# Four transformer blocks on one core: new instruction orders and PSUM banks, and a written-out start for the first six periods

## The chip, the core and the metric

The kernel runs on one core of a Trainium2 chip. TensorE (PE) multiplies, VectorE (DVE), ScalarE (ACT) and GpSimd (POOL) work on tiles in on-chip memory, and SyncE (SP) issues nearly all DMAs into one queue. Each engine runs its own instructions strictly in the order in which they are written, and semaphores tie the engines together. The metric is the device time of one execution in microseconds (us).

## The reference

Sixteen sequences of 128 tokens and 144 channels pass through four blocks (layers 0 to 3) that differ in details. Layer 3 stands for all; layer 1 uses RMS norms, layer 2 layer norms with weights, and only layers 1 and 3 normalise q and k:

```python
mod = silu(c) @ w_ada + b_ada
sh_msa, sc_msa, g_msa, sh_mlp, sc_mlp, g_mlp = split(mod, 6)
xn = ln(x) * (1 + sc_msa) + sh_msa
q, k, v = (xn @ w_qkv + b_qkv).reshape(B, N, 3, 16, 9)
q, k = ln(q) * qn_g + qn_b, ln(k) * kn_g + kn_b
attn = softmax(einsum('bqhd,bkhd->bhqk', q, k) * 9 ** -0.5)
x = x + g_msa * (einsum('bhqk,bkhd->bqhd', attn, v) @ w_proj + b_proj)
xn2 = ln(x) * (1 + sc_mlp) + sh_mlp
x = x + g_mlp * (gelu(xn2 @ w1 + b1) @ w2 + b2)
```

## The kernel before, in words

The work is numbered by batch b = 0 to 63 (16 sequences in each of four layers) and by pair p = 0 to 31 (two batches). x stays on chip. One batch goes through these steps, each a small function that does nothing when its number is out of range:

- DVE `modulate1`, `modulate2` (L1119, L1131) make the modulated rows hs. POOL `split1` to `split4` (L1459 to L1477) split their last 16 channels into bf16 parts. In layers 1 and 3 POOL's `scale1` and `shift1` lie between.
- PE `hT` transposes (L613, L614), ACT `copy_hA`, `copy_hB` fetch the result, PE `qkv_mm` multiplies (L631, L632).
- ACT `copy_v` and `first_part` (L878), DVE `remainder` (L1146), ACT `second_part` (L886) and POOL `third_part` (L1508) write q and k in three bf16 parts into `stack`. In layers 1 and 3 the norm of q and k (DVE from `square_sums` to `normalised`, POOL `gain`, `bias`) comes first.
- SP `stack_rows` (L335) transposes `stack` by DMA into qkT. PE `query_scores` (L645) makes scores in four banks, DVE `maxima` (L1247) takes the maximum of each row, POOL `max1` to `max4` split it, PE `mT_tr` (L655) and ACT `copy_mT` turn it, and SP `maxima_rows` (L345, two DMAs) writes it as three rows into qkT. `key_scores` (L668) then gives the scores less their maximum, transposed. ACT `exps` (L900) follows, and PE `values` (L685).
- ACT `copy_oT`, PE `ob`, DVE `sums` and `divided`, PE `oT_tr`, ACT `copy_otA` and `copy_otB`, PE `proj` (L721, L722), DVE `gate` (L1278) and POOL `add1` end the attention.

A pair then goes on: DVE statistics, POOL `root2`, DVE `modulate2_1`, `modulate2_2`, POOL `split2_1` to `split2_4`, PE `h2T`, PE `fc1` (L754, L755; chunks 0 to 4 in the banks F_BANK), ACT `gelu` 0 to 2 (L952), PE `fc2` (L768, into W_BANK), DVE `gate2` (L1328) and `add2` (L1335). The same pair's next layer starts eight pairs later from the statistics taken there (`stats1` to `root1`).

Every engine has one loop over periods t = 0 to 39. A period does one pair's worth of every step, each for a batch or pair that lies a fixed number behind t: a software pipeline. At the start most calls find their number out of range, so the first periods are the same order with holes. On PE every write into a PSUM bank is preceded by a wait (`s01_after`, `k01_after`, `f0_after` and so on) for the engine that read the bank's last contents. Those lists follow from the order and from the table of banks.

SP loads in between: `load_mod` (L247) spreads 432 KB of modulation values for one pair and one half block, `load_ws` (L275) fetches 414.6 KB of weights that DVE splits in four steps (`split_weights`), and `first_loads(t)` holds the loads of layer 0 and of layer 1's weights.

## Time and profile before

| | before |
|---|---|
| median of 3 runs | 606.71 us (604.11 to 608.62) |
| profiled execution, own time | 605.08 us |
| its span | 603.3 us |
| PE busy | 546.8 us (91%) |
| DVE busy | 471.7 us (78%) |
| ACT busy | 455.8 us (76%) |
| POOL busy | 394.2 us (65%) |
| mean granted PE clock | 0.948 of full |

The span runs from the first to the last instruction, and the own time adds 1.8 us around it. Busy shares are means over stages with different limits, so the rows further below are read by stretch.

### The profile page before, as it was taken

Reading aid. Unit: us, or ns where it says so; the run is one execution under the profiler, and the core shown is the slowest. Engines: PE = TensorE matmul, PEld = TensorE weight load, DVE = VectorE, ACT = ScalarE, POOL = GpSimd, SP = SyncE. Lnnn points to the kernel's source line nnn. Section 1 sums busy time; section 2 is a strip of 40 time slices with the busy share of each in tenths; the row PEclk is TensorE's granted clock in tenths of the full one; section 3 lists DMA queues with packets and bytes.
Section 4 is the critical chain, followed back from the end, with each engine's and each line's share of the span. In section 5 each row is a group of like instructions: output and inputs, shape, how many; then the busy total and the mean of one; then the engine's idle time right before and its main releaser. Section 6 shows DMA issues by size and latency. Waiting matters only on the chain.

```text
span 603.3 us, 19683 instructions
## 1 busy us (share of the span) xinstructions
PE 546.8 (91%) x6304; PEld 380.6 (63%) x6304; DVE 471.7 (78%) x1447; ACT 455.8 (76%) x1127; POOL 394.2 (65%) x1100
## 2 busy tenths in 40 slices
PE   6456689999999999999999999999999999999987
PEld 1123346677767766667676677777667666666765
DVE  2645556777999999999888888887989999989531
ACT  1024447878989998889788888878888988888764
POOL 3243334557677778777766655566888899997542
PEclk7855877999999999999999999999999999999999
DMA  8845487775554475384544455495344333333210
GB/s 228 278 61 128 109 180 181 171 176 145 150 114 114 131 133 131 99 209 122 126 117 110 111 131 133 133 194 137 108 122 108 97 90 81 74 72 82 49 32 30
DMA packets 162554, 75.35 MB, mean 125 GB/s; under 512 B 138634, under 2 KB 160266, under 8 KB 162454
## 3 DMA queue, kind: packets, MB, share of 16 engines
q1 hardware_dynamic: 160630, 71.92, 49.2%
q10 hardware_dynamic: 1824, 2.19, 1.2%
q8 instruction: 53, 0.87, 0.6%
q14 instruction: 47, 0.39, 0.2%
HBM read 38.34 MB, written 1.40 MB: 66 GB/s over the span
## 4 chain that ended last, share of the span: by engine, by line
PE 30%; DVE 27%; POOL 15%; issue 12%; DMA 9%; ACT 4%; SPq 1%; DVEq 1%; POOLq 0%; ACTq 0%
DVE mx L1247 11%; DMA qkT<-stack 6%; PE bank L768 5%; PE bank L685 5%; PE bank L631 3%; PE bank L754 3%; PE bank L645 2%; PE bank L668 2%; PE bank L721 2%; DVE stack L1239 1%; POOL x L1549 1%; POOL qy L1493 1%; PE bank L613 1%; POOL bs L1477 1%; POOL qy L1499 1%
## 5 line engine op out<-in xcount | busy, mean ns | idle before, releaser
L1247 DVE TENSOR_REDUCE mx<-bank 128x4 f32<-128x512 f32 x256 | 161.1, 680 | 16.1 <-PE bank L645 16.1
L900 ACT ACTIVATE e<-bank 128x512 f32<-128x512 f32 x256 | 146.7, 602 | 14.4 <-PE bank L668 13.6
L1508 POOL TENSOR_TENSOR stack<-rem,stack 128x144 bf16<-128x144 f32 x128 | 57.2, 458 | 73.7 <-ACT stack L886 73.7
L768 PE MATMUL bank<-w,gT 128*128 128x144 f32 (+1 forms) x640 | 103.0, 293 | 0.6 <-DVE mx L1247 0.6
L754 PE MATMUL bank<-h2A,wa 128*128 128x256 f32 x320 | 97.4, 394 | 6.5 <-DVE mx L1247 4.6
L768 PEld LDWEIGHTS bank<-w,gT 128*128 128x128 f32 (+1 forms) x640 | 86.5, 190 | 12.7 <-DVE mx L1247 8.8
L685 PE MATMUL bank<-e,v 128*32 128x128 f32 x2048 | 84.3, 283 | 4.0 <-ACT e L900 2.4
L685 PEld LDWEIGHTS bank<-e,v 128*32 128x32 f32 x2048 | 50.0, 110 | 34.4 <-issue 24.7
L631 PE MATMUL bank<-wa,hA 128*128 128x432 f32 x128 | 67.8, 614 | 3.3 <-DVE rem L1146 1.9
L754 PEld LDWEIGHTS bank<-h2A,wa 128*128 128x128 f32 x320 | 48.3, 189 | 21.9 <-DVE mx L1247 10.0
L886 ACT CAST stack<-rem 128x576 bf16<-128x576 f32 x64 | 49.0, 766 | 8.6 <-DVE rem L1146 7.0
L952 ACT ACTIVATE gT<-bank 128x512 f32<-128x512 f32 (+1 forms) x96 | 49.7, 520 | 5.5 <-PE bank L755 5.2
L645 PE MATMUL bank<-qkT 60*128 60x128 bf16 x1024 | 44.4, 226 | 9.4 <-DMA qkT<-stack 9.4
L668 PE MATMUL bank<-qkT 63*128 63x128 bf16 x1024 | 46.3, 221 | 5.1 <-issue 3.1
L645 PEld LDWEIGHTS bank<-qkT 60*128 60x128 bf16 x1024 | 31.4, 98 | 28.2 <-issue 13.7
L907 ACT COPY oT<-bank 128x256 f32<-128x256 f32 x64 | 23.8, 372 | 30.4 <-PE bank L685 30.4
L668 PEld LDWEIGHTS bank<-qkT 63*128 63x128 bf16 x1024 | 29.9, 95 | 24.4 <-issue 18.5
L755 PE MATMUL bank<-h2B,ws 99*128 99x256 bf16 x160 | 43.8, 274 | 0.0
L1459 POOL TENSOR_TENSOR bs<-hs,zeros 128x48 bf16<-128x48 f32 x64 | 18.8, 293 | 37.2 <-DVE hs L1131 35.7
L1278 DVE TENSOR_TENSOR gated<-bank,mod 128x144 f32<-128x144 f32 x64 | 19.4, 303 | 28.7 <-PE bank L722 28.7
L936 ACT ACT_TABLE_LOAD x32 | 41.1, 1283 | 0.6
L940 ACT ACT_TABLE_LOAD x31 | 39.8, 1283 | 0.6
(143 smaller groups left out, 1289.2 us busy)
## 6 DMA issues: line engine op xcount, KB each, us to landing
mod<-mod_scratch SPq DMA_DIRECT2D x60, 432.0 KB, 4.0
wa<-in_wcat SPq DMA_DIRECT2D x4, 576.0 KB, 5.9
qkT<-mT SPq DMA_DIRECT2D x128, 6.0 KB
mod<-in_wcat SPq DMA_DIRECT2D x4, 432.0 KB, 6.8
mod<-mod_scratch ACTq DMA_DIRECT2D x4, 432.0 KB, 6.0
ws_raw<-in_wlast SPq DMA_DIRECT2D x4, 414.6 KB
w<-in_w2cat SPq DMA_DIRECT2D x4, 360.0 KB, 6.3
out_x<-x SPq DMA_DIRECT2D x8, 144.0 KB, 1.9
```

What stands on the lines that cost most here:

```text
L631: pe.matmul(dst, hA[:, par, :], wa[:, w, QKV:QKV + 3 * C], start=True, stop=False)
L645: mm = pe.matmul(bank[S_BANK[par][2 * h + half]][:, a * T:(a + 1) * T], qT[r, u, i, :], kT[r, u, i, :], start=True, stop=True)
L668: mm = pe.matmul(bank[K_BANK[par][2 * h + half]][:, a * T:(a + 1) * T], kT[r, u, i, :], qT[r, u, i, :], start=True, stop=True)
L685: mm = pe.matmul(bank[AV_BANK[par]][VW * a:VW * (a + 1), h * T:(h + 1) * T], v_flat[:, at_head:at_head + VW], e[:, par, g * GRP + a, :], s ...
L754: pe.matmul(dst, wa[:, w, cols], h2A[:, par, :], start=True, stop=False)
L755: pe.matmul(dst, ws[:, w, cols], h2B[:, par, :], start=False, stop=True).then_inc(fc1_pe[c], 1)
L768: mm = pe.matmul(bank[W_BANK][:, u * C:(u + 1) * C], gT[0:k, par, c, u * T:(u + 1) * T], w2[0:k, w, c, :], start=(c == 0), stop=(c == FC - 1))
L886: act.copy(dst, src).then_inc(x2_rdy, 1)
L900: act.activation(e[:, par, g * GRP:(g + 1) * GRP, :], bank[K_BANK[par][g]][:], ACT.Exp, scale=float(D) ** -0.5).then_inc(e_rdy[g], 1)
L952: act.activation(gT[0:m, p % 2, cs, :], bank[F_BANK[k]][0:m, 0:width], ACT.Gelu_apprx_tanh if p < 2 * PAIRS else ACT.Gelu).then_inc(gelu_r ...
L1247: dve.tensor_reduce(mx[:, par, g * GRP:(g + 1) * GRP], bank[S_BANK[par][g]][:].rearrange("p (h k) -> p h k", k=T), AX_X, ALU.max).then_inc ...
L1508: pool.tensor_tensor(slots[:, of, k, 0:D], heads(rem[:, par, :])[:, of, :], slots[:, of, 3, 0:D], ALU.subtract).then_inc((x3q_rdy, x3k_rdy ...
```

## The change

Three things change, and no arithmetic does.

First, the loops now run from t = 6 to 38, and what stood in the periods before is written out call by call for each engine and for SP's queue: 12 `hT`, 11 `qkv_mm`, 8 `query_scores`, 7 `key_scores`, 6 `values` and the first pair's MLP, in an order that is not periodic. The numbers shift by one (`hT(2 * t)` for `hT(2 * t - 2)`), so 33 loop periods stand where 33 stood.

Second, the order inside a period changes. On PE the two halves of `key_scores(2t-5)` are adjacent, then `ob` and `proj`; `hT(2t)` moves ahead of `values(2t-5, 0)`; the halves of `key_scores(2t-4)` swap. On DVE `gate2` comes before `modulate1(2t+1)` and `first_slots` moves to the period's end. On POOL the splits for `hT(2t)` come before the work on maxima. In SP's queue `next_mod2` is first of its period, ahead of `stack_rows(2t-3)`, where it stood behind `maxima_rows`.

Third, the banks are dealt out anew, and with them PE's waits.

```diff
-WS_AT = (0, 3, 12, 20)
-WA_AT = 24
+WS_AT = (0, 2, 11, 19)
+WA_AT = 23
...
-S_BANK = (6, 2, 3, 5), (4, 7, 3, 2)
-K_BANK = (3, 2, 7, 5), (3, 4, 5, 6)
-T2_BANK, W_BANK = 6, 4
-F_BANK = 5, 6, 7
+S_BANK = (4, 2, 5, 3), (4, 7, 3, 2)
+K_BANK = (2, 7, 6, 3), (6, 4, 2, 5)
+T2_BANK, W_BANK = 7, 5
+F_BANK = 5, 6, 5
...
             def s23_after(b):
                 if b % 2 == 0:
-                    after((k0_read, b - 2), (s2_read, b - 1), (oT_read, b - 4), (k0_read, b - 3),
-                          (s2_read, b - 2))
+                    after((w_read, b // 2 - 4), (f2_read, b // 2 - 4), (f0_read, b // 2 - 4), (mT_read, b - 2),
+                          (k3_read, b - 3), (s2_read, b - 2))
...
             def f2_after(p):
-                after((s1_read, 2 * p + 7), (ob_read, 2 * p + 4), (av_read, 2 * p + 4), (k2_read, 2 * p + 4),
-                      (f2_read, p - 1))
+                after((f0_read, p), (mT_read, 2 * p + 6), (k3_read, 2 * p + 5), (s2_read, 2 * p + 6),
+                      (w_read, p - 1), (f2_read, p - 1))
             def w_after(p):
-                after((s0_read, 2 * p + 7), (av_read, 2 * p + 5), (k1_read, 2 * p + 5), (w_read, p - 1))
+                after((f2_read, p), (f0_read, p), (mT_read, 2 * p + 6), (k3_read, 2 * p + 5),
+                      (s2_read, 2 * p + 6), (w_read, p - 1))
...
-            for t in range(NP + 8):
-                copy_otA(2 * t - 9)
...
+            copy_hA(0)
+            copy_hB(0)
+            first_part(0)
+            copy_v(0)
+            copy_hA(1)
+            copy_hB(1)
+            copy_hB(2)
+            second_part(0)
...
+            for t in range(6, NP + 7):
+                copy_hB(2 * t - 1)
```

DVE at the start of the first block, before. The last row of the conditioning (m_sb) is first, and the three rows from BN_STATS to var are the statistics of four batches:

```order
L1019 TENSOR_TENSOR m_sb<-bank,shb 128x144
L1119 SCALAR_TENSOR_TENSOR hs<-x,mv,mod 128x144
L1065 BN_STATS st<-x 128x6 x4
L1069 BN_AGGR mv<-st 128x2 x4
L1072 TENSOR_SCALAR var<-mv 128x4
L1119 SCALAR_TENSOR_TENSOR hs<-x,mv,mod 128x144
L1131 SCALAR_TENSOR_TENSOR hs<-hs,rstd,mod 128x144 x2
```

The same place now (L1302, L1306 and L1309 are the statistics, L1356 is `modulate1`, L1368 is `modulate2`):

```order
L1256 TENSOR_TENSOR m_sb<-bank,shb 128x144
L1302 BN_STATS st<-x 128x6 x4
L1306 BN_AGGR mv<-st 128x2 x4
L1309 TENSOR_SCALAR var<-mv 128x4
L1302 BN_STATS st<-x 128x6 x4
L1306 BN_AGGR mv<-st 128x2 x4
L1309 TENSOR_SCALAR var<-mv 128x4
L1302 BN_STATS st<-x 128x6 x4
L1306 BN_AGGR mv<-st 128x2 x4
L1309 TENSOR_SCALAR var<-mv 128x4
L1356 SCALAR_TENSOR_TENSOR hs<-x,mv,mod 128x144
L1368 SCALAR_TENSOR_TENSOR hs<-hs,rstd,mod 128x144
```

All three remaining sets of statistics moved ahead of the first `modulate1`; they stood one by one between the first periods.

SP's queue from the last setup transfer on, before (DMA_TRANSPOSE is `stack_rows`, L345 `maxima_rows`, L247 `load_mod`, L275 `load_ws`, and wa a layer-1 weight):

```order
L271 DMA mod_scratch<-m_sb 16x432 x6
L275 DMA ws_raw<-in_wlast 99x1072
L335 DMA_TRANSPOSE qkT<-stack 128x16x128
L247 DMA mod<-mod_scratch 128x2x432 x2
L335 DMA_TRANSPOSE qkT<-stack 128x16x128
L345 DMA qkT<-mT 3x8x128 x2
L335 DMA_TRANSPOSE qkT<-stack 128x16x128
L345 DMA qkT<-mT 3x8x128 x2
L247 DMA mod<-mod_scratch 128x2x432 x2
L335 DMA_TRANSPOSE qkT<-stack 128x16x128
```

And now:

```order
L271 DMA mod_scratch<-m_sb 16x432 x6
L335 DMA_TRANSPOSE qkT<-stack 128x16x128
L275 DMA ws_raw<-in_wlast 99x1072
L335 DMA_TRANSPOSE qkT<-stack 128x16x128
L345 DMA qkT<-mT 3x8x128 x2
L335 DMA_TRANSPOSE qkT<-stack 128x16x128
L345 DMA qkT<-mT 3x8x128 x2
L247 DMA mod<-mod_scratch 128x2x432 x2
L335 DMA_TRANSPOSE qkT<-stack 128x16x128
```

The load of ws moved behind the first transposition, and the first two modulation loads from behind the first transposition to behind the third.

PE in a loop period, from the last `fc1` chunk to the first `fc2`, with bank numbers, before:

```order
L754 MATMUL bank7<-h2A,wa 128x256
L755 MATMUL bank7<-h2B,ws 128x256
L631 MATMUL bank0<-wa,hA 128x432
L632 MATMUL bank0<-ws,hB 128x432
L768 MATMUL bank4<-w2,gT 128x144 x3
```

And now:

```order
L780 MATMUL bank5<-h2A,wa 128x256
L781 MATMUL bank5<-h2B,ws 128x256
L657 MATMUL bank0<-wa,hA 128x432
L658 MATMUL bank0<-ws,hB 128x432
L794 MATMUL bank5<-w2,gT 128x144 x3
```

The order is the same, but chunk 4 and `fc2` now share bank 5 with chunks 0 and 1, so chunk 4 follows `gelu` 0, `fc2` follows `gelu` 2, and the next period's `query_scores(2t-4, 1)`, also in bank 5, follows `gate2`.

## Rows read from the trace of the kernel before

**Rows 1.** The page, part 1: busy us, share of the span, instructions.
```profile
PE 546.8 (91%) x6304; PEld 380.6 (63%) x6304; DVE 471.7 (78%) x1447; ACT 455.8 (76%) x1127; POOL 394.2 (65%) x1100
```

**Rows 2.** Stretches: length, busy PE, PEld, DVE, ACT, POOL, granted clock, DMA share, GB/s.
```profile
64.00:82.00 18.00, 12.98 (x158) 7.72 (x156) 10.23 (x25) 9.22 (x28) 7.12 (x21) 0.81 0.41 95
82.00:99.00 17.00, 13.98 (x153) 8.20 (x148) 10.96 (x31) 8.43 (x27) 7.48 (x26) 0.70 0.77 158
...
124.50:539.70 415.20, 401.46 (x4888) 288.61 (x4889) 369.16 (x1148) 356.46 (x886) 311.78 (x872) 1.00 0.50 123
539.70:603.30 63.60, 55.56 (x621) 42.65 (x615) 32.72 (x97) 44.83 (x97) 31.99 (x81) 0.99 0.21 53
```

**Rows 3.** The same view for the fill, from the first transposition's landing on.
```profile
43.77:111.20 67.43, 54.06 (x567) 32.90 (x571) 41.73 (x104) 36.70 (x99) 26.57 (x88) 0.73 0.65 144
```

**Rows 4.** DVE in order of time (start us, us, instruction) around the first modulate1.
```profile
23.49 0.30 DVE L1019 TENSOR_TENSOR m_sb<-bank,shb 128x144 f32<-128x144 f32 x1
24.07 0.37 DVE L1119 SCALAR_TENSOR_TENSOR hs<-x,mv,mod 128x144 f32<-128x144 f32 x1 [0.29 <-DMA mod<-mod_scratch]
...
25.74 0.17 DVE L1072 TENSOR_SCALAR var<-mv 128x4 f32<-128x4 f32 x1
```

**Rows 5.** ACT in order of time: the first batch's first_part.
```profile
35.70 0.44 ACT L878 CAST stack<-bank 128x288 bf16<-128x288 f32 x1
```

**Rows 6.** SP's queue in order of time (time to issue, not to land).
```profile
38.48 3.04 SPq L335 DMA_TRANSPOSE qkT<-stack  x1
41.58 1.07 SPq L247 DMA_DIRECT2D mod<-mod_scratch  x2
...
111.79 0.46 SPq L253 DMA_DIRECT2D w<-in_w2cat  x1
...
113.76 4.54 SPq L335 DMA_TRANSPOSE qkT<-stack  x1
```

**Rows 7.** PE in order of time; in brackets the idle time before and its releaser.
```profile
28.49 0.45 PE L613 MATMUL bank<-idf,hs 128*128 128x128 f32 x1 [6.90 <-POOL bs L1477]
...
31.28 0.57 PE L632 MATMUL bank<-ws,hB 99*128 99x432 bf16 x1
...
49.95 1.03 PE L645 MATMUL bank<-qkT 60*128 60x128 bf16 x16 [1.37 <-DMA qkT<-stack]
...
77.77 1.81 PE L631 MATMUL bank<-wa,hA 128*128 128x432 f32 x2
...
106.36 0.89 PE L631 MATMUL bank<-wa,hA 128*128 128x432 f32 x2
```

**Rows 8.** DMA issues from 111.5 to 114 us: KB each, us to landing.
```profile
w<-in_w2cat SPq DMA_DIRECT2D x1, 360.0 KB, 6.8
qkT<-stack SPq DMA_TRANSPOSE x1, 6.7
```

**Rows 9.** DMA issues of the whole span: KB each, median us to landing.
```profile
mod<-mod_scratch SPq DMA_DIRECT2D x60, 432.0 KB, 4.0
...
qkT<-stack SPq DMA_TRANSPOSE x64, 3.7
```

**Rows 10.** Who PE waited for, 205.9 to 274.6 us (layer 1): total, times, longest.
```profile
PE bank L613 <- POOL bs L1477: 1.0, 3, 0.4
```

**Rows 11.** The same from 437.6 to 539.7 us (layer 3).
```profile
PE bank L754 <- DVE mx L1247: 3.5, 6, 0.8
```

**Rows 12.** PE in order of time, layer 2: end of fc2, even and odd query_scores.
```profile
325.50 0.66 PE L768 MATMUL bank<-w,gT 128*128 128x144 f32 x4
...
326.67 0.70 PE L645 MATMUL bank<-qkT 60*128 60x128 bf16 x16
...
335.23 0.62 PE L645 MATMUL bank<-qkT 60*128 60x128 bf16 x16
```

**Rows 13.** DVE in the same period: modulate1, then gate2.
```profile
326.38 0.90 DVE L1119 SCALAR_TENSOR_TENSOR hs<-x,mv,mod 128x144 f32<-128x144 f32 x1
327.20 0.45 DVE L1328 TENSOR_TENSOR gated<-bank,mod 128x288 f32<-128x288 f32 x1
```

More of the change, by code:

```diff
@@ new lines, in _ @@
+            query_scores(2, 1)
+            query_scores(2, 0)
+            values(0, 1)
+            key_scores(1, 0)
+            key_scores(1, 1)
+            ob(0)
+            values(1, 0)
+            mT_tr(2)
+            values(1, 1)
+            oT_tr(0)
+            query_scores(3, 0)
+            proj(0)
+            hT(6)
+            query_scores(3, 1)
+            hT(7)
+            ob(1)
+            key_scores(2, 0)
+            qkv_mm(6)
+            mT_tr(3)
+            key_scores(2, 1)
@@ new lines, in _ @@
+            values(2, 0)
+            query_scores(4, 0)
+            query_scores(4, 1)
+            values(2, 1)
+            oT_tr(1)
+            ob(2)
+            key_scores(3, 0)
+            key_scores(3, 1)
+            proj(1)
+            hT(8)
+            values(3, 0)
+            mT_tr(4)
+            oT_tr(2)
+            values(3, 1)
+            proj(2)
+            query_scores(5, 0)
+            ob(3)
+            query_scores(5, 1)
+            qkv_mm(7)
+            key_scores(4, 0)
@@ new lines, in _ @@
+            qkv_mm(8)
+            hT(9)
+            mT_tr(5)
+            key_scores(4, 1)
+            values(4, 0)
+            query_scores(6, 0)
+            query_scores(6, 1)
+            values(4, 1)
+            oT_tr(3)
+            qkv_mm(9)
+            ob(4)
+            key_scores(5, 0)
+            key_scores(5, 1)
+            proj(3)
+            hT(10)
+            values(5, 0)
+            h2T(0)
+            oT_tr(4)
+            values(5, 1)
+            proj(4)
+            mT_tr(6)
@@ new lines, in _ @@
+            copy_oT(4)
+            exps(5, 0)
+            exps(5, 1)
+            exps(5, 2)
+            second_part(8)
+            exps(5, 3)
+            copy_h2A(0)
+            copy_hB(10)
+            copy_otA(4)
+            copy_otB(4)
+            copy_hA(10)
+            copy_h2B(0)
+            copy_oT(5)
+            copy_mT(6)
+            gelu_table(0)
+            gelu(0, 0)
+            copy_v(9)
+            first_part(9)
+            gelu(0, 1)
+            gelu(0, 2)
+            exp_table(0)
@@ new lines, in _ @@
+            modulate2(5)
+            modulate2(6)
+            first_slots(2)
+            maxima(0, 3)
+            maxima(0, 2)
+            maxima(0, 1)
+            maxima(0, 0)
+            remainder(2)
+            remainder(3)
+            maxima(1, 3)
+            maxima(1, 0)
+            maxima(1, 2)
+            maxima(1, 1)
+            first_slots(3)
+            modulate1(7)
+            modulate2(7)
+            maxima(2, 2)
+            maxima(2, 0)
+            maxima(2, 1)
+            maxima(2, 3)
@@ new lines, in _ @@
+            sums(0)
+            split_weights(1, 0)
+            divided(0)
+            remainder(4)
+            first_slots(4)
+            remainder(5)
+            first_slots(5)
+            maxima(3, 1)
+            gate(0)
+            maxima(3, 0)
+            maxima(3, 3)
+            maxima(3, 2)
+            sums(1)
+            modulate1(8)
+            modulate1(9)
+            divided(1)
+            split_weights(1, 1)
+            modulate2(8)
+            modulate2(9)
+            maxima(4, 1)
@@ new lines, in _ @@
+            divided(3)
+            first_slots(7)
+            modulate1(10)
+            modulate1(11)
+            modulate2(10)
+            modulate2_1(0, 1)
+            modulate2_1(0, 0)
+            modulate2(11)
+            modulate2_2(0, 1)
+            modulate2_2(0, 0)
+            maxima(6, 0)
+            maxima(6, 3)
+            maxima(6, 2)
+            maxima(6, 1)
+            sums(4)
+            first_slots(8)
+            remainder(8)
+            divided(4)
+            gate(3)
```

757 lines of the change are left out of this document (534 added, 223 removed).

## The prediction

> **What bounds the kernel now.** I read the page first. PE is busy for 91% of the span, DVE for 78%, ACT and POOL less [rows 1]. Then I cut the span into stretches, because a mean hides where the missing 9% lies. From 124.5 to 539.7 us PE is busy for 401.46 of 415.20 us at full clock [rows 2]: 13.7 us of idle over some 25 periods of about 16.6 us. PE's own work sets the time there. In the drain it is busy for 55.56 of 63.60 us, 8.0 idle. The rest lies at the start. From the landing of the first transposition to the end of the first pair's fc2, 43.77 to 111.20 us, PE is busy for 54.06 of 67.43 us, at a mean granted clock of 0.73 [rows 3]. So 13.4 us are idle, and much of the busy time is at 1.2 GHz. In two stretches of it the clock was 0.81 and 0.70 of full [rows 2].
>
> The reader should see in those rows that at most some 35 us of PE idle are to be had from 43.8 us on (13.4 + 13.7 + 8.0), that the steady part can give little, and that the start can give most. The new order leaves the drain's calls as they were but for the loop's small swaps, so I put nothing on it.
>
> **The start: what it loses.** DVE now does three sets of statistics before the first modulate1. One set, with its hops, is 1.5 us: it ran from the end of modulate1 (24.07 + 0.37) to 25.74 + 0.17 [rows 4]. Three of them, from 23.49 + 0.30, end at 28.3, where modulate1 began at 24.07 before. The loss is not 4.2 us, since hT(0) stood at 28.49 [rows 7], 4.4 us behind that modulate1, and about 2.2 of those were one set, a second modulate1 and a root that stood between. 28.3 + 2.2 gives hT(0) at 30.5: **+2.0 us**. The statistics that left the later periods cost nothing there, as DVE had gaps.
>
> **The start: the first two transpositions.** Before, first_part(0) ran at 35.70 [rows 5], behind ACT's copies for batch 2; its source, qkv(0), was done at 31.28 + 0.57 [rows 7], so 3.8 us were lost in ACT's order. Now it follows batch 0's copies directly. With hT(0) 2.0 later, I put the first transposition at about 37.0 instead of 38.48 [rows 6]: 38.48 + 2.0 - 3.5. The next one stood behind two loads of 432 KB issued at 41.58 [rows 6] and ended at 49.95, when query_scores(1) began [rows 7]. Now one load of ws (414.6 KB) is ahead of it, and the two loads go behind the third transposition. What does a transposition cost behind a load? Alone it takes 3.7 us [rows 9]. At 113.76 it took 6.7 and landed at 120.46, 1.9 us after the w2 load issued at 111.79 landed (111.79 + 6.8 = 118.59) [rows 6, 8]. So part of it overlaps the load, and 1.9 is my price. The ws load, issued near 40 and as large as one that takes 4.0 us [rows 9], lands by 44.5, and batch 1's transposition at 46.4: 3.5 us earlier than before. The chain through maxima, mT and the two small row transfers then meets qkv(4) and qkv(5) in PE's order, which now come before key_scores(0), so I carry only **-3.5** from hT's own +2.0, net **-1.5**.
>
> The Trainium skill (page "DMA: Bandwidth & Descriptors", section "Queues, rings and completion order") says that each DMA engine takes one queue's descriptors in ring order. Read as "the transposition starts when the load has ended", that would give 44.5 + 3.7 = 48.2 instead of 46.4, and the sum below would come out 1.8 us higher. The rows show the 1.9, and the sum goes by them.
>
> **The start: the rest of the fill.** From 43.77 on, 13.4 us of PE idle are on offer [rows 3]. The written-out order places hT, qkv and one or two batches of query_scores where PE stood in front of a transposition or of mT. It can't take away the chains themselves: scores, maxima, mT, the row transfers, scores again and exps follow one another in each batch, and early on only two or three batches are in flight. The bounds are 0 (PE only waits elsewhere) and -13.4. I take **-5**, about 40%, because the first third of the stretch holds too few batches to fill the gaps and the last 12 us hardly have any. Sum of the fill: **-6.5** (bounds +2.0 and -15).
>
> **The loop's order and banks.** Some waits go. In layer 1 PE's hT waited 1.0 us in all for POOL's split4 [rows 10], which now stands earlier. proj, which at times waited for maxima, now stands behind two more steps. In layer 3 chunk 4 of fc1 waited 3.5 us over six periods for maxima [rows 11]; in bank 5 it waits for gelu 0 instead, which comes earlier, but fc2 then waits for gelu 2, which ended just before fc2 began. What chunk 4 gains, fc2 may wait for, and I count it as nothing.
>
> New waits come. query_scores(2t-4, 1) writes bank 5 and must wait for gate2. In the quoted period fc2 ended at 326.16, the second half of query_scores would begin near 327.0, and gate2 ended at 327.65 [rows 12, 13]: unchanged, this would cost 0.65 us. But the modulate1 of 0.90 us ahead of gate2 [rows 13] now stands behind it, and first_slots too, so gate2 can start as fc2 ends. I take nothing, except where DVE splits weights just before (eight periods, up to 1.3 us more). next_mod2's load now stands ahead of the odd batch's transposition. It lands about 4.0 us after its issue and the transposition 1.9 later, or 3.7 after its own issue [rows 8, 9]; in the quoted period that is 327.7 + 4.0 + 1.9 = 333.6, and PE came to it at 335.23 [rows 12]. It is covered by 1.6 us; without that cover each period would pay what is late. next_weights puts three weight loads ahead of two transpositions, an estimated 1 us each.
>
> Removed about 4 (the 1.0 of [rows 10] and as much again at each of three other places, h2T, proj and mT, which is my estimate), added about 2: **-2** for the loop (bounds -13.7, all its idle, and +16, which is 0.65 in each of 25 periods).
>
> **The sum.** 605.1 of the profiled execution, less 6.5 and less 2, is 596.6. The runs' median is 606.7, 1.6 above that execution, so I put the new median at **598.0**.
>
> **The rivals.**
>
> *The clock stays up.* In 64 to 99 us PE ran at 1.2 GHz for some 17 us (0.38 x 18 + 0.60 x 17 [rows 2]), and the same two matmuls take 1.81 us there and 0.89 at full [rows 7]. If the fuller order keeps PE busy, the work there, about 13 us by the stretches' busy share of 0.77 [rows 2], shrinks by half: 6 us more, hence 592. For it: the clock was high wherever PE had no gaps. Against it: the chains leave gaps. The Trainium skill ("TensorE: Matmul & The Clock Gate", Part 1) has the low level as the default that activity lifts; the granted clocks of these stretches agree, and it would give this rival if the gaps close.
>
> *Bank 5 stalls PE.* If DVE stays as late as in the quoted period, each of 25 periods costs 0.65 us, 16 in all, and the loop's gain of 2 turns into a loss: 606.7 - 6.5 + 16 = 616. From 0.5 us per period on, it is slower than before by over 1%. For it: in the quoted period gate2 began 1.0 us after fc2's end. Against it: two DVE steps moved out of its way, and where PE waits for gate2 it need not wait for DVE's maxima later. Half of it (0.3 us) gives 608.
>
> *The fill does not shorten.* The loads are the same bytes in less time, and the DMA share was already 0.77 in 82 to 99 us [rows 2]. If transpositions go on setting the pace, only the loop's change is left, with the start's +2 offset by ACT's order: about 605.
>
> **How the numbers follow.** Forecast (593 to 603) 0.52; clock stays up 0.18; bank 5 partly, or the fill not shorter (603 to 610) 0.20; bank 5 fully 0.10. A measurement of this kernel can tell about 1% (6 us) from no change, so the borders are 600.6 and 612.8. Of the forecast about nine tenths lie below 600.6, and all of the clock's case: faster 0.64. Slower has most of the last case: 0.09. The rest is 0.27. The range, 586 to 610, leaves out the extreme of the clock's case and the full stall.
>
> **What would show it.** hT(0) near 30.5 and the first transposition's issue near 37. query_scores(1) near 46.4. gate2 of the first pair, at the end of the fill's stretch (111.2) before, near 104.7. In the loop, no wait of PE's query line for gate2 except around the weight splits, no wait of the odd query_scores for a transposition, and periods in layer 1 some 0.2 to 0.4 us shorter. The prediction is wrong if gate2 of the first pair comes after 109, or if PE's idle time from there to the drain is above 20 us.

## The result, and the profile after

| | before | after |
|---|---|---|
| median | 606.9 us (604.11 to 608.62) | 615.7 us (614.89 to 617.48) |
| ratio of the times, 95% interval | | 1.0153 [1.0108, 1.0199] |
| profiled execution | 605.08 us | 617.48 us |
| mean granted PE clock | 0.948 | 0.946 |

The kernel became 1.5% slower; 598.0 us, faster, was forecast, and the range ended at 610. The profiled executions lie 12.4 us apart, the medians 8.8. PE and DVE are busy for 5.8 and 3.6 us more than in [rows 1], ACT as long and POOL 2.9 us less, in a longer span (page, part 1):

```profile
PE 552.6 (90%) x6304; PEld 386.9 (63%) x6304; DVE 475.3 (77%) x1447; ACT 455.7 (74%) x1127; POOL 391.3 (64%) x1100
```

The marks of the start came as forecast. After, PE and SP's queue in order of time:

```profile
29.77 0.45 PE L639 MATMUL bank<-idf,hs 128*128 128x128 f32 x1 [8.83 <-POOL bs L1831]
...
36.36 1.71 SPq L335 DMA_TRANSPOSE qkT<-stack  x1
...
45.14 1.03 PE L671 MATMUL bank<-qkT 60*128 60x128 bf16 x16 [2.43 <-DMA qkT<-stack]
```

These answer to 28.49, 38.48 and 49.95 [rows 6, 7]. The fill shrank from the 67.43 us of [rows 3] to 63.20, and gate2 of the first pair came at 103.4 instead of 111.2. What follows is easiest to read from one mark per pair, the start of gate2 on DVE. Pairs are counted from 0; layer 0 ends with pair 7, and so on. The attention that runs at a mark is four pairs ahead of it, so the marks of pairs 7 to 10 fall into layer 1's attention and those of 20 to 26 into layer 3's. The lengths between such marks in the profiled executions, in us:

| | to pair 0 | 1, 2 | 3 to 6 | 7 to 10 | 11 to 19 | 20 to 26 | 27 to 31 |
|---|---|---|---|---|---|---|---|
| before | 111.2 | 32.8 | 65.1 | 68.9 | 145.5 | 119.4 | 57.1 |
| after | 103.4 | 39.2 | 65.4 | 74.2 | 146.0 | 121.5 | 62.8 |

So 7.8 us are won, 6.4 of them lost within two pairs, and then 5.3 (layer 1's part), 2.1 (layer 3's) and 5.7 (the end) are added. Each mark is from one execution, and the first moves most: in the runs below with the new start and the new loop it came between 101.8 and 107.9. The stretches of the windows view (columns as in [rows 2]; the fill, pairs 1 and 2, 7 to 10, 21 to 26, the end), after:

```profile
40.20:103.40 63.20, 50.93 (x568) 30.92 (x571) 40.66 (x103) 37.22 (x96) 28.18 (x88) 0.81 0.65 145
103.40:142.50 39.10, 33.59 (x394) 24.93 (x392) 24.25 (x74) 26.90 (x67) 17.59 (x60) 0.91 0.62 162
207.90:282.20 74.30, 67.36 (x793) 48.91 (x785) 69.94 (x214) 60.09 (x151) 55.41 (x148) 0.95 0.51 127
445.50:549.60 104.10, 98.93 (x1174) 69.09 (x1172) 94.02 (x286) 88.03 (x223) 91.79 (x236) 1.00 0.40 90
549.60:615.70 66.10, 55.58 (x590) 42.63 (x590) 30.60 (x90) 41.98 (x89) 30.12 (x74) 0.94 0.17 44
...
103.40:549.60 446.20, 422.01 (x5074) 305.24 (x5072) 384.63 (x1177) 369.02 (x922) 316.51 (x903) 0.98 0.52 124
```

Between the fill and the drain PE is idle for 24.2 us (446.20 less 422.01), and in three stretches behind the fill the granted clock fell below full.

In the second pair (22.1 us, 16.8 before) one wait of 3.87 us makes most of the loss. PE, ACT and SP's queue:

```profile
99.87 0.58 SPq L316 DMA_DIRECT2D qk_g<-in_qkaff  x1
100.50 0.46 SPq L317 DMA_DIRECT2D qk_b<-in_qkaff  x1
101.00 0.95 SPq L247 DMA_DIRECT2D mod<-mod_scratch  x2
...
101.14 0.26 ACT L1019 COPY mT<-bank 48x128 bf16<-48x128 bf16 x1 [2.41 <-PE bank L681]
...
101.99 0.47 SPq L253 DMA_DIRECT2D wb<-in_wproj  x1
102.50 0.46 SPq L275 DMA_DIRECT2D ws_raw<-in_wlast  x1
103.01 1.52 SPq L345 DMA_DIRECT2D qkT<-mT  x2
104.57 0.44 SPq L247 DMA_DIRECT2D mod<-mod_scratch  x1
106.11 4.54 SPq L335 DMA_TRANSPOSE qkT<-stack  x1
...
110.00 1.03 PE L694 MATMUL bank<-qkT 63*128 63x128 bf16 x16 [3.87 <-DMA qkT<-mT]
```

mT of batch 7 is ready at 101.40. Its two transfers of 6 KB are issued at 103.01 behind six loads (1.8 MB), and key_scores(7) gets them at 110.0.

In layer 1 it is a wait of query_scores for bank 5. DVE and PE:

```profile
224.04 1.87 DVE L1262 SCALAR_TENSOR_TENSOR ws_tmp<-ws_part,part_mask,ws_raw 99x1072 f32<-99x1072 bf16 x1
...
225.47 0.40 PE L671 MATMUL bank<-qkT 60*128 60x128 bf16 x8
...
225.84 0.90 DVE L1358 TENSOR_SCALAR hs<-x,rstd 128x144 f32<-128x144 f32 x1
...
226.96 0.42 DVE L1565 TENSOR_TENSOR gated<-bank,mod 128x288 f32<-128x288 f32 x1
...
227.48 0.40 PE L671 MATMUL bank<-qkT 60*128 60x128 bf16 x8 [1.61 <-issue]
```

A weight split and modulate1 stand ahead of gate2, and the second half of query_scores starts when gate2 has read the bank. The profile names no releaser, but the times leave only gate2.

### The profile page after: what moved, and what is told of

Same layout as the page of the kernel before. It is cut to its first block, busy times and chain, and to the rows that moved or that the text cites. A ratio compares the mean times of both kernels' runs of the same rounds, so it can differ in the third digit from the quotient of the medians.

```text
span 615.7 us, 19685 instructions
## 1 busy us (share of the span) xinstructions
PE 552.6 (90%) x6304; PEld 386.9 (63%) x6304; DVE 475.3 (77%) x1447; ACT 455.7 (74%) x1127; POOL 391.3 (64%) x1100
## 4 chain that ended last, share of the span: by engine, by line
PE 37%; DVE 25%; issue 11%; POOL 9%; DMA 8%; ACT 6%; SPq 2%; ACTq 1%; DVEq 0%; POOLq 0%
PE bank L794 10%; DVE mx L1484 9%; DMA qkT<-stack 5%; PE bank L780 4%; PE bank L711 4%; PE bank L694 4%; PE bank L657 3%; PE bank L671 3%; POOL qy L1853 2%; POOL qy L1847 2%; PE bank L747 1%; ACT e L1027 1%; DMA qkT<-mT 1%; PE bank L724 1%; ACT gT L1079 1%
## 5 line engine op out<-in xcount | busy, mean ns | idle before, releaser
L1027 ACT ACTIVATE e<-bank 128x512 f32<-128x512 f32 x256 | 141.9, 600 | 15.1 <-PE bank L694 14.5
L794 PE MATMUL bank<-w,gT 128*128 128x144 f32 (+1 forms) x640 | 105.8, 299 | 5.5 <-ACT gT L1079 5.5
L794 PEld LDWEIGHTS bank<-w,gT 128*128 128x128 f32 (+1 forms) x640 | 88.3, 193 | 20.1 <-ACT gT L1079 17.0
L711 PE MATMUL bank<-e,v 128*32 128x128 f32 x2048 | 85.9, 287 | 2.4 <-ACT e L1027 2.1
L657 PE MATMUL bank<-wa,hA 128*128 128x432 f32 x128 | 65.6, 596 | 1.1 <-ACT hB L971 1.1
L694 PE MATMUL bank<-qkT 63*128 63x128 bf16 x1024 | 43.7, 225 | 12.3 <-DMA qkT<-mT 6.1
L1079 ACT ACTIVATE gT<-bank 128x512 f32<-128x512 f32 (+1 forms) x96 | 48.2, 523 | 8.0 <-PE bank L781 7.6
L1877 POOL TENSOR_TENSOR m<-mx,zeros 128x16 bf16<-128x16 f32 x64 | 14.5, 226 | 55.4 <-DVE mx L1484 54.2
```

The lines of the kernel that those rows point to most:

```text
L657: pe.matmul(dst, hA[:, par, :], wa[:, w, QKV:QKV + 3 * C], start=True, stop=False)
L694: mm = pe.matmul(bank[K_BANK[par][2 * h + half]][:, a * T:(a + 1) * T], kT[r, u, i, :], qT[r, u, i, :], start=True, stop=True)
L711: mm = pe.matmul(bank[AV_BANK[par]][VW * a:VW * (a + 1), h * T:(h + 1) * T], v_flat[:, at_head:at_head + VW], e[:, par, g * GRP + a, :], s ...
L794: mm = pe.matmul(bank[W_BANK][:, u * C:(u + 1) * C], gT[0:k, par, c, u * T:(u + 1) * T], w2[0:k, w, c, :], start=(c == 0), stop=(c == FC - 1))
L1027: act.activation(e[:, par, g * GRP:(g + 1) * GRP, :], bank[K_BANK[par][g]][:], ACT.Exp, scale=float(D) ** -0.5).then_inc(e_rdy[g], 1)
L1079: act.activation(gT[0:m, p % 2, cs, :], bank[F_BANK[k]][0:m, 0:width], ACT.Gelu_apprx_tanh if p < 2 * PAIRS else ACT.Gelu).then_inc(gelu_r ...
```

## The experiments

Every ratio is that of a kernel's times to those of the kernel before on the same chip. The changed kernel has 1.0153, and its moves are measured against that. Where the banks differ, or start and loop are mixed (e3, e8 to e10, e13 to e17), PE's written lists of waits give way to one rule, which waits for the bank's last user; no run changes that rule alone.

### Which part: the start or the loop

**New start, old loop (e13).**

```diff
+            once(hT, 0)
+            once(qkv_mm, 0)
...
             for t in range(NP + 8):
-                fc2(t - 7, 1, (3, 4))
+                once(fc2, t - 7, 1, (3, 4))
...
-                first_loads(t)
+                once(first_loads, t - 1)
```

> The written-out start of the changed kernel on every engine and in SP's queue, and then the loops of the kernel before with its banks (PE's waits follow from the order and the table; calls that the start has made are left out of the loop; first_loads one period later, as in the changed kernel). So the start alone is new. Theory A (the start is worth 7 us at gate2 of the first pair, about 4 to 5 us of it are given back at key_scores(7) behind the loads, and what made the changed kernel slower is its loop): gate2 of the first pair near 104, of the third 139 to 141 (144.0 before), layers 1 and 3 with the periods of before (68.9 us for pairs 7 to 10, 119.3 for 20 to 26), and a time of 602 to 605 where the kernel before has 606.5. Rival B (a start that runs ahead crowds the queue and loses its gain in any loop): 606 to 609.

607.52 us, 1.0024 [1.0000, 1.0049]. gate2 of the first pair came at 108.0 and not near 104: 3.2 us were won there, and pairs 1 and 2 (38.4 us, 32.8 before) gave back 5.6.

**Old way of starting, new loop (e14).**

```diff
-            hT(0)
-            qkv_mm(0)
...
-            for t in range(6, NP + 7):
+            for t in range(NP + 7):
```

> The loops and banks of the changed kernel, run from period 0 with holes as the kernel before does it, without the written-out start. So the loop alone is new. Theory A (the loop costs what the start does not give back): gate2 of the first pair comes no earlier than near 111, layer 1 takes 73 to 74 us for pairs 7 to 10, layer 3 121.5 for pairs 20 to 26, transpositions behind next_mod2 cost 3 to 7 us, and the time is 616 to 622. Rival B (the loop's losses come from the crowded start alone): 606 to 611.

619.77 us, 1.0227 [1.0205, 1.0249]. Theory A has the time, but not the start: gate2 of the first pair came at 107.0 and not near 111, with hT(0) at 25.26, the first transposition at 35.52 and query_scores(1) at 45.08. So in that execution the new order gained 4.2 us there without the written-out start. Pairs 1 and 2, 7 to 10, and 21 to 26 with the new start alone and then with the new loop alone (windows):

```profile
108.00:146.40 38.40, 34.66 (x402) 25.34 (x405) 24.73 (x75) 27.74 (x68) 18.38 (x60) 0.91 0.65 166
211.70:280.60 68.90, 64.87 (x765) 45.56 (x764) 65.69 (x210) 59.40 (x148) 55.86 (x147) 1.00 0.58 137
443.70:546.70 103.00, 97.60 (x1174) 69.17 (x1171) 93.03 (x287) 88.67 (x224) 93.24 (x234) 1.00 0.39 91
```

```profile
107.00:148.10 41.10, 34.16 (x394) 24.76 (x398) 24.30 (x74) 26.72 (x67) 18.41 (x62) 0.92 0.65 161
213.40:287.60 74.20, 66.13 (x794) 47.38 (x788) 70.35 (x214) 59.57 (x151) 56.09 (x148) 0.98 0.54 128
451.30:555.50 104.20, 99.04 (x1175) 69.17 (x1179) 94.06 (x287) 88.17 (x224) 92.00 (x236) 1.00 0.40 90
```

The loop and its banks make the loss: 2.3% alone. No run parts the loop's order from its banks. With the old loop layer 1 is back at 68.9 us, with the new one it has its 74.2, and DVE, with the same calls to do, is busy there for 70.35 us instead of 65.69. The start is worth 0.7% in front of the new loop (the intervals are barely apart) and nothing (+0.2%) in front of the old. Theory A was right on the loop; on the start rival B was, since pairs 1 and 2 gave back what it won there too.

**The same with the queue put right** (e15, two moves of the next group).

```diff
+            once(maxima_rows, 7)
             once(first_loads, 5)
-            once(next_ws, 2)
-            once(maxima_rows, 7)
...
-                if t in (WS_AT[1] + 3, WS_AT[2] + 3):
+                if t in (10, WS_AT[2] + 3):
```

> e13_start_only with maxima_rows(7) ahead of first_loads(5) and layer 2's weights loaded two loop periods into layer 0's steady part. Theory A: the second and third pair take 32 to 33.5 us together, so that the start's 7 us are kept, and the time is 599 to 602, below both kernels. Rival B (another transposition pays): 603 to 607.

608.15 us, 1.0027, above even rival B's 607. Pairs 1 and 2 took 35.6 us, but gate2 of the first pair came at 110.9.

### SP's queue

**maxima_rows(7) first (e1).**

```diff
             stack_rows(8)
+            maxima_rows(7)
             first_loads(5)
             next_ws(2)
-            maxima_rows(7)
```

> The changed kernel (615.7 us) with one move in SP's queue of the written-out start: maxima_rows(7) goes ahead of the five loads of first_loads(5) and the load of next_ws(2). In the changed kernel mT of batch 7 was ready at 101.4 us, its two row transfers were issued behind 1.8 MB of loads at 103.0, and key_scores(7) stood still for 3.9 us (106.13 to 110.0); the second pair's period was 22.1 us, where it was 16.8 before, at a mean granted clock of 0.84. Theory A (the loss sits in separate places, and this is the first): the 3.9 us of waiting and about 1.4 us of slow clock go, the second pair's period falls to about 17 us, and the time is about 610.4. Rival B (the pipeline has run ahead of itself, so the next batch's chain is late anyway): key_scores(7) starts near 106.5, but PE then waits for batch 8, whose mT came at 115.0, and gate2 of the second pair stays near 125; the time is 614 to 616.

616.67 us, 1.0189 [1.0150, 1.0228]: rival B, a little above its range; pairs 1 and 2 took 40.2 us. The wait passed to the next transfer (SP's queue and PE):

```profile
107.22 6.76 SPq L335 DMA_TRANSPOSE qkT<-stack  x1
...
116.06 1.03 PE L671 MATMUL bank<-qkT 60*128 60x128 bf16 x16 [3.82 <-DMA qkT<-stack]
```

**Loads later (e5).**

```diff
-                elif t == 5:
+                elif t == 7:
                     sp.dma_start(qk_g[:], ...
-                if t in (WS_AT[1] + 3, WS_AT[2] + 3):
+                if t in (9, WS_AT[2] + 3):
...
-                if t == 7:
+                if t == 8:
                     dve.wait_ge(ld_qk, 32)
```

> The changed kernel with maxima_rows(7) ahead of first_loads(5), as in e1_maxima7, and with 0.85 MB of loads moved out of the crowded stretch to later periods: qk_g and qk_b (432 KB) from first_loads(5) to the end of period 7, the weights of layer 2 (next_ws(2), 414.6 KB) from the end of the start to the end of period 9 (and DVE's scaling of qk_g one period later, so that it doesn't wait for the load). In e1_maxima7 the wait only moved: key_scores(7) came in time, but query_scores(9) then stood 3.82 us for a transposition that was issued at 107.22 behind seven loads (2.2 MB, issued from 103.49 to 106.45) and took 8.8 us; query_scores(11) stood 2.5 us for one that took 8.1. Theory A (the queue has more bytes than it can move while the start runs ahead, and that is what gives the start's gain back): without the 0.85 MB the transposition of batch 9 lands near 112, the wait at 112 to 116 falls under 1 us, the second and third pair's periods together fall from 40.2 us to 34 to 36 (32.9 before), and the time is 609 to 612. Rival B (the transpositions come late by their own chain, from ACT and POOL, or the next loads stand in the way as much): the two periods stay near 39 to 40 us, and the time is 615 to 617.

619.33 us, 1.0221, more than either theory gave. The second pair fell to 16.0 us, as theory A had it, but the third rose to 22.1: two loads at the end of period 6 and next_mod2 stood ahead of the odd transposition, which took 9.1 us, and PE waited 3.39 us for it. One period on, behind the late qk_g and qk_b and again next_mod2, it waited 2.11. Wherever loads end a period, next_mod2 joins them and the odd transposition pays.

**next_mod2 behind (e6).**

```diff
-                next_mod2(t - 6)
                 stack_rows(2 * t - 3)
                 next_mod1(t - 4)
                 maxima_rows(2 * t - 4)
+                next_mod2(t - 6)
```

> The changed kernel with one move in SP's queue: next_mod2(t-6) goes from the first place of a period, ahead of the odd batch's transposition, to behind maxima_rows(2t-4), where it stood before the change. Theory A (the 432 KB ahead of the transposition are what the odd query_scores wait for): the waits of the odd query_scores for a transposition (1.6 us at 133.8, 0.33 us at 254.1) go, and so does part of the 3.9 us at 106, since next_mod2 of the first pair then stands behind; the time falls by 2 to 4 us, to about 612.5. Rival B (what counts is how many bytes are in the queue at the start, and in layer 1 the norm's chain on DVE): the load then stands ahead of the even batch's transposition, the sums are the same, and the time is 614.5 to 617.

611.93 us, 1.0090 [1.0058, 1.0123]: theory A, though its interval and the changed kernel's overlap a little. Pairs 1 and 2 fell to 33.8 us, almost to before's 32.8.

**The mirror: the kernel before with next_mod2 first (e11).** The same four lines the other way round, in the old loop.

> The kernel before with one part of the change alone: next_mod2 goes to the first place of SP's period, ahead of the odd batch's transposition. Theory A (the 432 KB ahead of that transposition cost time whatever the rest of the order is): 2 to 4 us are added, most of it in the first pairs, to 608.5 to 610.5. Rival B (it costs only where the start has run ahead and the queue is full; with before's slower start the transposition is covered by more than a microsecond): 605 to 607.5, as without the move.

614.27 us, 1.0112 [1.0070, 1.0155], more than either theory gave. One move of one load costs the kernel before 7 us. Around pair 10, where three weight loads of layer 2 and ws of layer 3 are issued, the queue shows why (SP and PE):

```profile
264.59 0.41 SPq L253 DMA_DIRECT2D wa<-in_wcat  x1
265.06 0.42 SPq L253 DMA_DIRECT2D wb<-in_wproj  x1
...
265.52 0.44 SPq L253 DMA_DIRECT2D w<-in_w2cat  x1
266.00 0.39 SPq L275 DMA_DIRECT2D ws_raw<-in_wlast  x1
266.52 0.38 SPq L247 DMA_DIRECT2D mod<-mod_scratch  x1
269.24 4.43 SPq L335 DMA_TRANSPOSE qkT<-stack  x1
...
277.19 0.83 PE L645 MATMUL bank<-qkT 60*128 60x128 bf16 x16 [2.43 <-DMA qkT<-stack]
```

The weights stand at the end of a period, next_mod2 at the start of the next and the odd transposition behind both, with nothing between that would let the queue run dry.

### Layers 1 and 3, and the drain

**Splits behind the even maxima (e2).**

```diff
                 maxima(2 * t - 4, 3)
+                for l in range(2, L):
+                    if 0 <= t - 1 - WS_AT[l] < 4:
+                        split_weights(l, t - 1 - WS_AT[l])
...
                 square_sums(2 * t - 1)
...
-                for l in range(1, L):
-                    if 0 <= t - WS_AT[l] < 4:
-                        split_weights(l, t - WS_AT[l])
```

> The changed kernel with one move in DVE's period: the weight splits (and the centring of layer 3's weights) go from the end of a period, where they stand ahead of gate2, to behind the maxima of the even batch, behind gate2. In the changed kernel query_scores(2t-4, 1) waited 1.61, 1.05, 0.33 and 1.61 us in layer 1 (periods of 18.0 to 19.0 us, where they were 16.9 to 17.7 before), each time with a split of 1.87 us on DVE just before gate2. Theory A (gate2 behind a split holds bank 5, and that holds PE): these waits go, with the clock that fell with them to a mean of 0.95, and the time falls by 4 to 6 us, to about 610.5. Rival B (DVE has no room in layer 1, and a split costs the same wherever it stands): the wait moves to oT_tr, ob or the odd maxima, PE is idle there as long, and the time is 614 to 617.

1.0184 [1.0135, 1.0234]: rival B, a little above its range. query_scores no longer waited for gate2, but PE waited elsewhere in the same stretch, and pairs 7 to 10 still took 74.2 us (waits of PE: total, times, longest):

```profile
PE bank L735 <- DVE o L1505: 2.9, 4, 1.2
PE bank L671 <- DMA qkT<-stack: 1.7, 1, 1.7
PE bank L694 <- DVE mx L1484: 1.6, 3, 0.5
```

**gate2 behind modulate1(2t+1) (e4).**

```diff
-                gate2(t - 6)
                 modulate2_2(t - 5, 0)
                 modulate1(2 * t + 1)
+                gate2(t - 6)
```

> The changed kernel with gate2 behind modulate2_2 and modulate1(2t+1) in DVE's period, where it stood relative to modulate1 in the kernel before; nothing else is moved. This puts about 0.9 us of DVE work between the end of fc2 and gate2 in every period, and query_scores(2t-4, 1) must wait for gate2. Theory A (bank 5 ties PE to gate2, and the new order of DVE is what kept that free in most periods): each of some 27 periods from the second pair to the drain pays 0.5 to 0.8 us, and the time rises by 13 to 22 us, to 629 to 638. Rival B (PE's queue has room there, or what it loses it gets back at the maxima): 616 to 620.

618.92 us, 1.0222 [1.0184, 1.0261], some 4 us more than the changed kernel: within rival B's range. Pairs 11 to 19 took 148.7 us (146.0), 0.3 us each; pairs 20 to 26 did not change (121.7). Bank 5 does tie PE to gate2, at less than half the price that I gave it.

**Chunk 4 in bank 2 (e3).**

```diff
-F_BANK = 5, 6, 5
+F_BANK = 5, 6, 2
```

> The changed kernel with chunk 4 of fc1 in bank 2 and no longer in bank 5 (PE's waits follow from the order and the new table). fc2 then shares bank 5 with chunks 0 and 1 alone and needs no gelu 2 for its first three chunks; chunk 4 waits for the first of the odd batch's maxima. In the changed kernel fc2 stood 0.37 us in each of seven pairs of layer 3, and in the drain 1.0 us once and 0.47 us four times, each for gelu 2; from 549.6 us to the end it took 5.7 us longer than the kernel before. Theory A (sharing bank 5 is what the drain lost by): the waits of fc2 go, 2.9 us in the drain with some 1.9 us of slower matmuls and up to 2.6 us in layer 3; the time falls by 4 to 7 us, to about 610. Rival B (the wait only changes its name, as chunk 4 then waits for maxima, which cost the kernel before 3.5 us in layer 3): layer 3 keeps its periods of 17.3 to 17.8 us, only the drain gains 2 us or less, and the time is 613.5 to 615.7.

614.70 us, 1.0123 [1.0093, 1.0153]: rival B's size. Layer 3 kept 121.5 us. The end took 58.7 us; it took 60.3 or 60.4 in most kernels with the shared bank, 62.8 in the changed kernel's profile and 57.1 before. The waits for gelu 2 from 549.6 us on in the changed kernel, which this removes:

```profile
PE bank L794 <- ACT gT L1079: 2.9, 5, 1.0
```

**split3 behind bias (e7).**

```diff
                 gain(2 * t - 1)
-                split3(2 * t + 1)
                 bias(2 * t - 1)
+                split3(2 * t + 1)
                 split4(2 * t + 1)
```

> The changed kernel with one move on POOL: split3(2t+1) goes behind bias(2t-1), where it stood before the change; now it stands between gain(2t-1) and that bias. In every run so far the periods of layer 3 were 17.3 us from pair 20 to 22 (17.2 before), and the chain of waits there no longer goes through PE: square_sums, Newton, halley, normalised, then POOL gain, bias, gain, split3 (0.43 us), bias, then ACT first_part, two gelus, the table load and squares, and round again. Theory A (layer 3 is bound by this ring, and split3 stands in it): the seven periods from pair 20 to 26 lose 0.3 us or more each, 121.5 us fall to 118.5 to 119.5 (119.3 before), and with some of it in layer 1 the time falls by 2 to 4 us, to about 612.5. Rival B (the ring has other slack, or DVE's own sum of work sets the period): the seven periods stay at 121 to 121.5 us and the time at 615 to 616.

618.05 us, 1.0203 [1.0166, 1.0241]. Neither: layer 3's seven pairs rose to 124.6 us. The chain of waits that I had read in the changed kernel's layer 3 was right as a chain:

```profile
488.00 0.81 POOL qy L1847
...
488.87 0.89 POOL qy L1853
489.76 0.75 POOL qy L1847
490.51 0.43 POOL bs L1825
490.94 0.84 POOL qy L1853
...
492.16 0.59 ACT gT L1079 x2
...
493.02 1.28 ACT L1067
```

But the move changed which instructions meet. In the changed kernel POOL is at split3 (L1825) when DVE's first_slots (L1476) starts to copy; with the move it is at bias (L1853). Both engines, in the changed kernel and then with the move:

```profile
490.48 0.46 POOL L1825 TENSOR_TENSOR bs<-bs_rem,zeros 128x32 bf16<-128x32 f32 x1
490.75 0.37 DVE L1476 COPY stack<-stack 128x640 bf16<-128x640 bf16 x1
```

```profile
491.89 0.89 POOL L1853 TENSOR_TENSOR qy<-qy,qk_b 128x288 f32<-128x288 f32 x1
492.06 0.92 DVE L1476 COPY stack<-stack 128x640 bf16<-128x640 bf16 x1
```

The 14 copies of these seven pairs took 8.7 us instead of 4.6; the pairs took 3.1 more. That the copies are what lengthened the pairs is argued from these sizes alone.

**variance2 ahead of remainder (e12).**

```diff
+                variance2(t - 4)
                 remainder(2 * t - 2)
                 first_slots(2 * t - 2)
                 maxima(2 * t - 3, 3)
-                variance2(t - 4)
```

> The changed kernel with one move on DVE: variance2(t-4) goes from between the odd batch's maxima to ahead of remainder(2t-2), where it stood relative to these before the change. In layers 1 and 3 DVE waits 0.87 us in front of that remainder (for first_part), while the maxima behind it are what key_scores and fc2 wait for; and in layer 1 variance2's three instructions between the maxima took 0.15, 0.40 and 0.39 us beside third_part on POOL. Theory A (DVE's work between gate2 and the last odd maxima is the ring that sets the period in layers 1 and 3): the seven periods from pair 20 lose 0.2 to 0.4 us each, pairs 7 to 10 lose 1 to 3 us together, and the time is 611.5 to 613.5. Rival B (the ring goes through POOL's gain and bias and ACT, and doesn't see those instructions): the periods of layer 3 stay at 17.3 us and the time at 615 to 617.

615.76 us, 1.0159: rival B for the time. Pairs 7 to 10 fell to 72.6 us, layer 3 stayed (121.2). variance2's two instructions that took 0.40 and 0.39 us in the changed kernel's layer 1 took 0.16 and 0.17 here.

### Together

**Four moves** (e8: next_mod2, the queue with late qk_g and qk_b, split3, chunk 4).

> Four moves together on the changed kernel: maxima_rows(7) ahead of first_loads(5) with qk_g, qk_b and layer 2's weights loaded later, next_mod2(t-6) behind maxima_rows(2t-4), split3(2t+1) behind bias(2t-1), and chunk 4 of fc1 in bank 2. Theory A (each takes away a loss at its own place: about 5 us in the second and third pair, 2 in layer 3, 1.5 in the drain, as measured for chunk 4 alone, 1 to 2 in layer 1): the gain of the start is kept, and the time is 604 to 607, level with the kernel before or a little below. Rival B (each loss is taken over by the next wait): 611 to 615.

610.16 us, 1.0069 [1.0041, 1.0096], between the theories: pairs 1 and 2 took 31.5 us, but pair 3 took 19.6 (16.3 before), behind the late load, and layer 3 took 125.3, with split3 moved.

**Three moves**, without split3 and without the late qk_g and qk_b (e9), then **with the splits** as well (e10).

> The changed kernel with three of the moves together: next_mod2(t-6) behind maxima_rows(2t-4), maxima_rows(7) ahead of first_loads(5) with layer 2's weights loaded at the end of period 9, and chunk 4 of fc1 in bank 2. It leaves out the two moves that lost time so far: split3 behind bias (layer 3's periods grew from 17.3 to 17.8 us) and the late load of qk_g and qk_b (a transposition issued behind it cost 2.2 us in the fourth pair). Theory A (the start's gain is kept once the transpositions no longer stand behind loads): the second and third pair take 31 to 33.5 us (39.2 in the changed kernel, 33.7 with next_mod2 moved alone), the fourth 15.7 (19.6 with the late load), the drain 1.2 us less; the time is 605 to 608.5. Rival B (the loads left in the queue hold one transposition or another up whatever the order): 610 to 613.

> The same three moves, and the weight splits behind the even batch's maxima as in e2_splits. There the waits of query_scores for gate2 went, but layer 1 did not get shorter: one odd query_scores waited 1.75 us for a transposition of 7.3 us that stood behind loads, and the rest went into waits for divided. With next_mod2 behind, that transposition is free. Theory A (e2_splits lost its gain to the transposition): pairs 7 to 10 take 70 to 72 us (74.1 with next_mod2 moved alone, 68.9 before) and the time is 2 to 4 us below that of the three moves. Rival B (a split is 1.3 us or more on DVE, whose own work sets the period in layer 1, wherever it stands behind gate2): pairs 7 to 10 take 73 to 74.5 us, and the time is within 1 us of the three moves.

607.21 us, 1.0020 [0.9995, 1.0045], and 606.11 us, 0.9990 [0.9964, 1.0015]. Pairs 7 to 10 took 74.7 and 72.1 us: the splits' place is worth about 2 us in layer 1 once the transpositions are free, 0.3% in the ratio, though the intervals overlap.

**With variance2, and with split3 (e16 and e17, on top of e10).**

> e10_three_splits (next_mod2 behind, maxima_rows(7) first with layer 2's weights later, chunk 4 in bank 2, splits behind the even maxima) with variance2(t-4) ahead of remainder(2t-2) as well. Theory A (in layer 1 DVE's work is what sets the period, so the 1.6 us that variance2's move alone took off pairs 7 to 10 come on top of the 2 us of the splits): pairs 7 to 10 take 70 to 71 us (72.1 without it, 68.9 before), and the time is 1 to 2 us below that of e10_three_splits, 604 to 605.5. Rival B (both moves take away the same wait): 72 us and no change, 606.

> The same with split3(2t+1) behind bias(2t-1) on POOL. Alone that move made layer 3's seven periods 124.6 us (121.5 without it), and the chain of waits there then went through the odd maxima, with variance2 between them, to key_scores and fc2. Theory A (two rings of nearly the same length: the one through POOL's bias is shortened by split3's 0.43 us, the one through the odd maxima by variance2's): with both moved the seven periods fall to 119 to 120 us, and the time is 1.5 to 2 us below e16_var2. Rival B (moving split3 delays split4 and hT(2t+1), which is what cost the 3 us): they stay at 124 to 125 us, and the time is 3 us above e16_var2.

605.33 us, 0.9986 [0.9963, 1.0010]: layer 1 stayed at 72.1, rival B. And 608.84 us, 1.0048 [1.0022, 1.0073]: pairs 20 to 26 took 124.3 us: rival B's figures, but as in e7 DVE's copies there took twice as long (0.62 us for 0.33). So the changed kernel can be brought back to the time of the kernel before by four moves, and I found none that is measurably faster than it.

## Why the prediction was wrong

**The marks of the start were right, but their cause is not shown.** hT(0) stood at 29.77 (30.5 forecast: +1.3 and not +2.0), the first transposition at 36.36 (37.0), query_scores(1) at 45.14 (46.4), gate2 of the first pair at 103.4 (104.7). The term of -6.5 measured -7.8 there. But the new loop without the written-out start (e14) has 35.52, 45.08 and 107.0 for the last three, and the written-out start in front of the old loop (e13) 108.0 for the last. So the marks come earlier with either part, and no run shows that the written-out order is what makes them. (The sum's own terms, 596.6 and 1.6, give 598.2 and not 598.0.)

**The step that failed first was to carry that term to the end.** I put the check at gate2 of the first pair, one pair too early. Pairs 1 and 2 returned 6.4 of the 7.8 us. At the end the start is worth some 4 us in front of the new loop and nothing in front of the old (e14, e13), where the sum has 6.5. That was my rival "the fill does not shorten", the same bytes in less time, but I looked for it in the fill's DMA share and gave it 605; it acts in the pairs behind, and in front of the old loop too. e1 and e5 show that it is not one transfer: the wait went from row transfers to a transposition, then to the next period's.

**"It is covered by 1.6 us" was the costliest of the steps that a single move can price.** I took next_mod2's price from one quoted period of layer 2, in which no other load was in flight when it was issued. It is hidden there. At the start and around the weight loads the queue is full when next_mod2 joins it, and the transposition behind pays for all. Of the waits that I ruled out, the odd query_scores for a transposition, the changed kernel has 1.60, 0.68 and 1.04 us. Moving the load back gave 0.6%, and the mirror cost the old loop 1.1%. My price for a transposition behind a load, 1.9 us after the load's landing, held in e1_maxima7: the last load landed at 114.33 and the transposition at 116.01, 8.8 us after its issue, where 3.7 is the median [rows 9]. The Trainium skill ("DMA: Bandwidth & Descriptors", "Queues, rings and completion order") has each DMA engine take a queue's descriptors in ring order; this wait agrees with it. Elsewhere the price is higher: the odd transposition that the changed kernel waits 1.60 us for landed at 135.35, 3.2 us behind a load that landed at 132.16. What I left out is that the load ahead may be the last of seven in a row.

**"Removed about 4, added about 2" had the wrong sign.** In place of the term of -2, the loop and its banks alone cost 13.8 us (e14). The waits that I listed did go: hT, h2T and proj are no longer among what PE waits with in layer 1. But periods there, which I had 0.2 to 0.4 us shorter, grew, that of pair 7 from 17.4 to 19.0 us. The exception that I named, gate2 behind a weight split, came true with 1.61, 1.05 and 1.61 us in three pairs, and up to half of layer 1's 5.3 us is in the splits' place (74.7 to 72.1 us, e9 to e10).

What I had at nothing without a reason is the new order's effect on how long DVE's own instructions take. In pairs 7 to 10 DVE was busy for 65.7 us before and for 69.9 after. Beside POOL's work, three steps of a weight split took 1.87, 1.32 and 1.88 us there, where they took 1.32, 0.70 and 1.32 before, and two instructions of variance2 about 0.40 us each, where they took 0.16 and 0.17. e12 undid the second (72.6 us) and e10 part of the first (72.1); kernels that leave this part alone took 73.4 to 74.7. e16 undid nearly all of both and still took 72.1. So some 1 to 2.6 of the 5.3 us have a cause that experiments bear out. The rest of layer 1's loss, and layer 3's 2.1 us, went only with the old loop and its banks, and their cause stays open. PE's idle time from the first pair to the drain, which I had named as a sign of being wrong above 20 us, was 24.2.

**"I put nothing on" the drain missed the banks.** Its calls are as they were, but fc2 now shares its bank with chunk 4 and waits for gelu 2 when no other work is left to fill PE. The end is about 3 us longer in most kernels with the new loop, and the shared bank is half of that (60.3 to 58.7); the other 2.4 of the 5.7 us above are in that one execution.

**The rival "bank 5 stalls PE" named 616 us, and 615.7 came, by another way, so its number is a coincidence.** Its price was 0.65 us in each of 25 periods. In the changed kernel the wait is there almost only around the splits; even with gate2 put late on purpose it cost 0.3 us per pair in layer 2 and nothing in layer 3. DVE's reordering did get gate2 out of the way, as I said against that rival.

## What to carry to other kernels

Price a load's place in a queue where the queue is fullest, not in a steady period: ask what was issued just before it, and which small transfer stands just behind. A gain at the start is only kept if everything with a fixed rate behind it, the loads above all, is ahead too; put the check two or three periods behind the gain. And when one loop is exchanged for another, cross the parts (old start with new loop, new start with old loop) before chasing single waits. Then compare how long the same instructions take in both: an order also decides which of them meet.

## What was not expected of the hardware

A split on DVE and a multiplication on POOL hold each other up. In the kernel before the split comes first, and POOL's takes 1.75 us, where the next one of its form, behind the split, takes 0.49:

```profile
224.59 1.32 DVE L1025 SCALAR_TENSOR_TENSOR ws_tmp<-ws_part,part_mask,ws_raw 99x1072 f32<-99x1072 bf16 x1
224.75 1.75 POOL L1443 TENSOR_TENSOR hs<-hs,mod 128x144 f32<-128x144 f32 x1 [0.17 <-DVE hs L1121]
...
226.58 0.49 POOL L1449 TENSOR_TENSOR hs<-hs,mod 128x144 f32<-128x144 f32 x1
```

In the changed kernel POOL is first (L1919, from 223.74 to 224.78), and the same split takes the 1.87 us shown above, 0.55 us more, in the stretch where PE waits for what stands behind it. The Trainium skill ("SBUF — State Buffer", "Who interferes with whom") says that a DVE instruction with two inputs in SBUF contends with a POOL instruction that reads SBUF, and that the order of issue decides which one waits; both orders here agree.
